# Fourth block's attention: another order of VectorE's adds and value reads

### What is the reference?

```python
residual = hidden_states                              # (4, 512, 512) float32
x = layer_norm(hidden_states, ln1_w, ln1_b)
q = (x @ q_w + q_b).reshape(B, LQ, H, HD).transpose(0, 2, 1, 3)
k = (encoder_hidden_states @ k_w + k_b).reshape(B, LK, H, HD).transpose(0, 2, 1, 3)
v = (encoder_hidden_states @ v_w + v_b).reshape(B, LK, H, HD).transpose(0, 2, 1, 3)
scores = jnp.einsum('bhqd,bhkd->bhqk', q, k) * scale
scores = jnp.where(mask, scores, mask_value)
attn = jax.nn.softmax(scores, axis=-1)
out = jnp.einsum('bhqk,bhkd->bhqd', attn, v)
out = out.transpose(0, 2, 1, 3).reshape(B, LQ, D)
hidden = out @ cproj_w + cproj_b + residual
# then layer norm, an MLP (512 -> 2048 -> 512, gelu) and its residual
```

### What was edited?

Only the order of VectorE's instructions in the loop changes. In the first slot the two reads of the projected values move ahead of the second and the third tile's `shift`. In the second and third slots the add of the previous element's third output tile moves from behind the fourth tile's `shift` to ahead of it. In the fourth slot the order stays.

```diff
                 else:
                     lows(b + 1, 0)
                     lows(b + 1, 1)
+                    take_values(0)
                 shift(b, 1)
                 if b:
                     split_mixed(b - 1, 2)
...
                 if b == 0:
                     lows(b + 1, 2)
                     lows(b + 1, 3)
+                    take_values(1)
                 elif more:
                     lows(b + 1, 0)
                     lows(b + 1, 1)
...
                         lows(b + 1, 2)
                         lows(b + 1, 3)
                         add_out(b - 1, 1)
-                else:
-                    take_values(0)
                 normalise(b, 1)
                 if not more:
                     add_out(b - 1, 1)
-                if b == 0:
-                    take_values(1)
+                elif b:
+                    add_out(b - 1, 2)
                 shift(b, 3)
-                if b:
+                if not more:
                     add_out(b - 1, 2)
-                if not more:
                     add_out(b - 1, 3)
                 normalise(b, 2)
```

### What did one profiled run look like?

The page is one execution under the profiler, slowest core; times in us unless marked ns, Lnnn a source line. Parts: engine busy times, 40 slices in busy tenths (PEclk is TensorE's granted clock), DMA queues, the critical chain, the costliest instruction groups (busy, mean ns, idle before and its releaser), DMA issues. The chain is left out here.

```text
span 2850.5 us, 30357 instructions
## 1 busy us (share of the span) xinstructions
PE 2679.5 (94%) x12328; PEld 1942.8 (68%) x12328; DVE 1454.8 (51%) x2278; ACT 787.9 (28%) x1375; POOL 386.5 (14%) x246
## 2 busy tenths in 40 slices
PE   9999999999799999879999999869999888799999
PEld 7778777877688887545454444348888766578887
DVE  6465565555844443235445454374434486763442
ACT  4322343223321111115344353431111143331110
POOL 0000000000130000014343343313000310130000
PEclk9999999999999999989999999789999999999999
DMA  4101110110100002021212121020000100100001
GB/s 187 60 30 45 45 60 30 45 45 1 63 16 15 30 0 87 32 55 47 49 42 67 41 57 53 24 107 15 30 15 0 67 1 0 63 1 30 30 1 59
DMA packets 35236, 117.23 MB, mean 41 GB/s; under 512 B 7957, under 2 KB 8086, under 8 KB 25626
## 3 DMA queue, kind: packets, MB, share of 16 engines
q1 hardware_dynamic: 35098, 115.30, 12.2%
HBM read 81.18 MB, written 7.34 MB: 31 GB/s over the span
## 5 line engine op out<-in xcount | busy, mean ns | idle before, releaser
L1534 DVE TENSOR_REDUCE l_top<-l_slot 128x1 f32<-128x512 f32 x256 | 170.5, 679 | 194.1 <-PE l_slot L1345 193.4
L1484 ACT ACTIVATE l_weighed<-l_across 128x512 f32<-128x512 f32 (+1 forms) x320 | 183.0, 595 | 304.2 <-PE l_across L1367 300.8
L546 PE MATMUL l_wide<-l_key_map,l_norm 128*128 128x260 f32 x1024 | 235.3, 383 | 2.7 <-ACT l_norm L701 2.3
L546 PEld LDWEIGHTS l_wide<-l_key_map,l_norm 128*128 128x128 f32 x1024 | 191.8, 190 | 32.1 <-ACT l_norm L701 2.7
L1367 PE MATMUL l_across<-l_q_stack,l_k_stack 99*128 99x512 f32 (+1 forms) x320 | 189.1, 598 | 12.3 <-ACT l_weighed L1484 9.3
L1215 POOL TENSOR_TENSOR l_paired<-l_weighed 128x2048 f32<-128x2048 f32 x32 | 145.6, 4550 | 404.0 <-ACT l_weighed L1484 343.8
L882 DVE TENSOR_TENSOR x<-l_added,x 128x512 f32<-128x512 f32 x128 | 87.0, 687 | 82.3 <-PE l_added L131 60.6
L1367 PEld LDWEIGHTS l_across<-l_q_stack,l_k_stack 99*128 99x128 f32 (+1 forms) x320 | 60.2, 190 | 98.4 <-issue 62.3
L1345 PE MATMUL l_slot<-l_k_stack,l_q_stack 97*128 97x512 f32 x256 | 112.9, 442 | 15.0 <-DMA l_k_stack<-l_k_parts 6.8
L2312 ACT ACTIVATE l2m_hidden<-l2m_up,columns 128x512 f32<-128x512 f32 x64 | 44.1, 691 | 272.5 <-PE l2m_up L131 267.6
L129 PE MATMUL l_added<-l_value_map_hi,l_probs_T_hi 128*128 128x512 f32 x256 | 112.8, 440 | 6.9 <-DVE x L882 2.4
(11 more groups left out here) (375 smaller groups left out, 5981.6 us busy)
## 6 DMA issues: line engine op xcount, KB each, us to landing
l_k_stack<-l_k_parts SPq DMA_DIRECT2D x192, 72.0 KB, 2.0
l_q_stack<-l_q_parts SPq DMA_DIRECT2D x192, 64.0 KB, 2.0
l_wk<-in_weights SPq DMA_DIRECT2D x9, 1024.0 KB, 4.9
l_wv<-in_weights SPq DMA_DIRECT2D x9, 1024.0 KB, 4.8
l_wo<-in_weights SPq DMA_DIRECT2D x9, 1024.0 KB, 4.8
l_wqT<-in_weights SPq DMA_DIRECT2D x8, 1024.0 KB, 6.9
l0m_raw<-in_weights SPq DMA_DIRECT2D x8, 1024.0 KB, 4.7
l2m_raw<-in_weights SPq DMA_DIRECT2D x8, 1024.0 KB, 4.7
```

Source lines behind the costliest of these rows:

```text
L546: last = pe.matmul(wide[:, j, 0:W], norm[:, k, at:at + P], key_map[:, k, b, :, :].rearrange("p h c -> p (h c)"), start=k == 0, stop=k == K ...
L1484: act.activation(weighed[0:height(c), (CHUNKS * g + c) % RING, j, :], across[0:height(c), use % 2, :], ACT.Exp)\
L1534: dve.tensor_reduce(top[:, t, j:j + 1], slot[:, i % 2, :], AX.X, ALU.max, negate=True).then_inc(s["top_ready"], 1)
```

### How long did it take before?

| what | value |
|---|---|
| time, median of 3 (lowest, highest) | 2845.31 us (2844.18, 2850.77) |
| profiled execution, its own time | 2852.24 us |
| its span | 2850.5 us |
| PE busy | 2679.5 us, 94% |
| DVE busy | 1454.8 us, 51% |
| ACT busy | 787.9 us, 28% |
| POOL busy | 386.5 us, 14% |
| mean granted TensorE clock | 0.97 |

### What happened to the run time?

The kernel needs nearly the same time, 0.2% less.

| | before | after |
|---|---|---|
| time, median of 22 runs each (lowest, highest) | 2847.57 us (2841.48, 2854.16) | 2841.36 us (2836.01, 2850.18) |
| ratio after to before, 95% interval | | 0.998, 0.9971 to 0.9989 |
| span of the profiled execution | 2850.5 us | 2845.4 us |
| PE busy | 2679.5 us | 2676.2 us |
| DVE busy | 1454.8 us | 1456.7 us |

The kernel became 0.2% faster: 6.2 us by the medians, 3 to 8 us by the interval. Single executions of one kernel spread by more than that (13 us between the lowest and the highest of before), so the traces are compared here over the fourth block's attention alone: from the start of its first scores (`l_score`) to the start of its last output add. That stretch took 2469.00 - 2285.17 = 183.83 us before and 2464.24 - 2285.57 = 178.67 us after, 5.16 us less.

A forecast was written before the change was run, and what follows sets the result against it. TensorE's own matmuls plus the waits VectorE imposes on it were taken as the bound. Slot gains of 1.5 + 3.0 + 3.0 = 7.5 us, or 4.3 us with both clock drops, led to 2838.5 us, range 2834.5 to 2843.

The forecast's parts named there:

- The first slot gives back 1.5 us of a 5.3 us wait: First slot, fourth block's attention: values taken earlier, but transposes wait for VectorE's last normalised tile, ending at 2323.55; about 1.5 us back.
- The values' reads add to the total: First slot: the early value reads' 1.5 us is counted in full beside 3.0 us from each of two later slots.
- The second and third slots give 3.0 us each at full clock: Early add starts the second query 3.7 us sooner; the third, needing ScalarE's copy, starts near 2357.95, not 2360.97: 3.0 us each.
- The new waits of about 2.6 us leave the clock up: Second and third slots: the low clock after the 3.9 us wait is counted as gone despite a new 2.6 us wait.
- the sum of 7.5 us: Fourth block's attention: 1.5 + 3.0 + 3.0 us gained over the first three slots, the fourth slot unchanged.
- the lower case: Second and third slots: if the new wait still draws a clock drop, 1.6 us is lost in each; sum 4.3 us.
- The reverse outcome: Later exponentials and new waits before the third query lengthen low clock, eating all gain and costing 2 us a slot: about 2849 us.

### Why was the prediction right, and where its terms were off?

The forecast was 2838.5 us, 6.8 us below the time measured before it, within 0.3%. The kernel went from 2847.57 to 2841.36 us, ratio 0.998 (0.9971 to 0.9989). That the medians differ by 6.2 us, so near to 6.8, is in part luck: the interval runs from 3 to 8 us, and the profiled part of the kernel where the change acts gave 5.16. The main cause is the third output tile's add, moved ahead of the fourth tile's mask, maximum and subtraction in the second and third slots: alone it gave a ratio of 0.9979 (0.9968 to 0.999) and took 5.31 us off the 183.83 us from the fourth attention's first scores to its last output add, against 5.16 us for the full change. This stretch is meant wherever one is named below.

**The first slot gives back 1.5 us of a 5.3 us wait, since the transposes need VectorE's last normalised tile.** Right: the transposes began 1.44 us sooner. The first query began earlier than forecast, though, at 2301.66 us and not at 2303.2, which brought nothing more. The wait for the values fell from 5.3 to 0.7 us, and 2.41 us of waiting for a query's copy, 0.4 us more ahead of the scores and 2.44 us ahead of the transposes appeared instead. VectorE has no gap from before the first tile's shift to the last normalised tile, except one of 0.5 us, and reordering it leaves the sum the same: it ended that tile 38.4 us behind the start of the first scores in both kernels, after the change at 2323.96 us, and the transposes began at 2324.05. That engines work through their programs in order is what makes this hold; the Trainium skill's page "PSUM — Partial Sum Buffer", section "Engine vs sequencer instructions", says that the queues of ScalarE and VectorE are strictly first in, first out, and the trace of the kernel after agrees for ScalarE: a query whose last matmul ended at 2351.41 us was copied at 2356.24, behind exponentials that could only start at 2355.28.

**The values' reads add to the total.** This was taken for granted in the sum, and in time it could not be shown. With them alone early the kernel measured 0.9991 (0.9981 to 1.0001) and the stretch was 184.24 us, 0.4 us longer than before: 1.0 and 0.8 us went to a longer low clock behind the unchanged 3.9 us waits of the two later slots. On top of the early add they showed nothing either: the full change took 178.67 us and the early add alone 178.52, with ratios of 0.998 and 0.9979, as a clock drop took 1.61 us where the early reads had brought about 1.5.

**The second and third slots give 3.0 us each at full clock.** The mechanism was right: the second query waits 0.24 instead of 3.90 us, then the third waits 2.25 us for ScalarE's copy of the first, which stands behind the fourth tile's exponentials. With that copy put ahead of them, on top of the change, the stretch lost 6.78 us more (ratio to before 0.9965, 0.9952 to 0.9978); put ahead without the change it lost nothing (183.83 us). The size was off. At full clock a slot gave 2.66 us, not 3.0. The prediction took 2360.97 us for the start of the third query, which is its second matmul: the twelve matmuls of the second query start from 2356.29 on, and the thirteenth, the first of the third query, at 2360.74. That is 0.23 us of the difference. The other 0.11 us is that the first matmul behind the new wait has the next one start after 0.34 us instead of 0.23.

Of these 2.66 us, 1.1 is shorter waiting and 1.6 is the low clock that followed the old wait and not the new one. So more than half of the term rests on the clock.

**The new waits of about 2.6 us leave the clock up.** This step, on which the sum of 7.5 us rests, held in one slot of the two profiled. In the second slot the clock fell to its lower level after 2.25 us (0.51 granted over 3.2 us), in the third it stayed at 1.00 after 2.28 us. The second slot gave 1.07 us, the third 2.65 us. With the add alone moved, the second slot had the same order, a 2.27 us wait and no drop, and was 1.61 us shorter than in the full change. The prediction had named that price, 1.6 us a slot, as the lower case.

So the sum 1.5 + 3.0 + 3.0 = 7.5 us came out in the profiled execution as 1.44 + 1.07 + 2.65 = 5.16 us. At full clock in both slots it would have been 1.44 + 2.66 + 2.66 = 6.8 us, worked out from the two traces.

**The reverse outcome,** that later exponentials would cost more than the earlier add brings, did not come. The exponentials' 0.6 us delay is part of the 2.25 us wait and already in the sum, and the one low clock that did follow a new wait left its slot 1.07 us of gain.

What stays open is how often either of the new waits meets a clock drop, and whether the longer low clock with the early reads alone comes from that order or from chance. Each kernel has one trace; of the four such waits in the two kernels with the add early and the copy late, one was followed by a drop.

### What carries over to other kernels?

When a wait is long, look for what releases the engine next once it is gone: here the add released the second query, and the copy in another engine's program released the third. An order change pays up to that second limit, and the two edits together are worth more than apart (5.16 and 0 us alone, 11.94 us together, 183.83 to 171.89; about 1.6 us of that hangs on one clock drop). Where an engine has no gaps up to the point that others wait for, reordering its work moves waits about and gains only what stood beyond its end, 1.44 us of 5.3 here.

### What did the runs show of the hardware?

The same wait is followed by different clocks. After 3.9 us for the add, six times in three kernels (the one before, the one with only the values' reads moved, the one with only ScalarE's copy moved), the clock fell every time, but for about 8 or 9 matmuls in four of them and for 12 or 13 in the two of the kernel with only the values' reads moved, worth 0.8 to 1.0 us a slot. After 5.3 us it fell in all three kernels that had that wait, for 13 or 14 matmuls. After 2.25 to 2.29 us it fell once in four, and after 2.4 us, twice in the first slot of each of three kernels, never. The Trainium skill, page "TensorE: Matmul & The Clock Gate", section "Part 1: The HAM clock gate", says that the clock follows recent activity in a window that runs free of the kernel, so that the number of slow matmuls varies from run to run; 8 to 13 slow matmuls behind one and the same 3.9 us wait fit that, but do not show it, as they come from one trace of each of three kernels, and the two waits of one kernel differ by no more than one or so.

A wait for a late VectorE tile ahead of the transposes was printed as "issue" (2.44 or 2.45 us, in three kernels). The end of VectorE's tile 0.1 us before each start told what it was.
